# VectorE clears 44 columns of a spare tile before its other work

### What does this kernel compute?

```python
shift = silu(conv4(x, conv_w) + conv_b)
r, k = split(shift @ in_proj_w.T)
u = sigmoid(x @ ch_gate_w0.T @ ch_gate_w1.T + ch_gate_b1) * x
sel, tau = softplus(mg[..., :M]), sigmoid(mg[..., M:])   # mg = shift @ mem_gate_w.T + mem_gate_b
k = k / max(norm(k), 1e-12) * sel ** tau
def step(S, inp):
    S = exp(g_t)[..., None] * S + k_t[..., None] * u_t[:, None, :]    # g = -sel * tau
    return S, SCALE * einsum('bm,bmd->bd', r_t, S)
x = layernorm(x + o + shift * residual_weight)
# second layer: best cluster of 8, best tile in it, its 16 columns
u = clip((x_slice - mn) / (mx - mn + 1e-08), 0.0, 1.0 - 1e-06)
delta = (b + s * x_local) * output_scale[tile_idx][:, None]
x = layernorm(x + (x + out))                             # out holds delta in the chosen columns
```

### What was edited?

After VectorE's first clear has been waited for, it clears the 44 columns of a new tile `spare`, one column to an instruction. Nothing reads the tile, and no semaphore is attached. The tile's declaration stands between `sg` and `key_u`, 176 bytes in each partition.

```diff
             sg = sb("sg", [P, NB, T], F16)
+            spare = sb("spare", [P, 44])
             key_u = sb("key_u", [P, CPG], U32)
...
                 v.memset(xT[0][:, :, 0:HIST], 0.0).then_inc(s_cv, 1)
                 dve.wait_ge(s_cv, 1)
 
+                for c in range(44):
+                    v.memset(spare[:, c:c + 1], 0.0)
+
                 def bias_parts():
```

### What does the profiler show before the change?

One profiled execution on the slowest core, in us unless ns is written; L12 is line 12 of the kernel. 1 busy time (PEld: TensorE's weight loads), 2 busy tenths in 40 slices (PEclk: granted clock), 3 DMA queues, 4 the chain that ended last, 5 costly groups with the idle time before them and its releaser, 6 DMA issues. The chain is left out here.

```text
span 1335.8 us, 31641 instructions
## 1 busy us (share of the span) xinstructions
PE 1105.5 (83%) x9278; PEld 754.2 (56%) x9278; DVE 1083.8 (81%) x2741; ACT 1026.4 (77%) x1868; POOL 823.7 (62%) x1647
## 2 busy tenths in 40 slices
PE   5889999898989898989989898989898998745520
PEld 4657666665757566666666566657575665421000
DVE  4789988787888787868888787878887887988874
ACT  4869888797878797878888786878787995524763
POOL 3145767675766566766656566756666676434675
PEclk9889999998999899999999998999899999755555
DMA  4122222221222222222222222213122225658999
GB/s 138 37 97 102 102 100 102 96 101 56 108 72 93 79 100 101 100 101 100 100 100 100 100 100 99 99 52 108 68 94 83 100 100 196 226 192 347 412 419 372
DMA packets 63711, 175.38 MB, mean 131 GB/s; under 512 B 11435, under 2 KB 22643, under 8 KB 63606
## 3 DMA queue, kind: packets, MB, share of 16 engines
q1 hardware_dynamic: 52118, 149.33, 30.3%
q10 hardware_dynamic: 5984, 23.07, 4.2%
q0 software_dynamic: 5504, 1.94, 1.1%
HBM read 69.06 MB, written 101.04 MB: 127 GB/s over the span
## 5 line engine op out<-in xcount | busy, mean ns | idle before, releaser
L1293 DVE SCALAR_TENSOR_TENSOR acc<-xT_all,cw_sb,acc 128x256 f32<-128x256 f32 x768 | 328.3, 495 | 1.3 <-ACT acc L924 1.3
L877 ACT ACT_TABLE_LOAD x130 | 166.8, 1283 | 4.6 <-POOL ident L1656 2.3
L608 PE MATMUL PR<-shT,w_rk_sb 128*64 128x128 f32 x2048 | 133.5, 286 | 18.0 <-ACT shT L933 18.0
L608 PEld LDWEIGHTS PR<-shT,w_rk_sb 128*64 128x64 f32 x2048 | 120.9, 144 | 42.4 <-ACT shT L933 31.0
L566 PE MATMUL OB<-th_all,AT 128*128 128x512 f32 x256 | 137.7, 665 | 1.0 <-ACT y_all L914 1.0
L528 PE MATMUL WKB<-w_sb,tS 128*128 128x512 f32 x256 | 136.4, 615 | 1.9 <-ACT th_all L902 1.9
L1750 POOL TENSOR_TENSOR nm<-ysum,consts 128x1 f32<-128x1 f32 x62 | 40.9, 660 | 157.0 <-ACT y_all L914 157.0
L924 ACT ACTIVATE acc<-xT_all,cb_sb,cw_sb 128x256 f32<-128x256 f32 x256 | 132.6, 591 | 3.7 <-DVE xT_all L1279 3.7
L1710 POOL TENSOR_TENSOR X<-bb 128x64 f32<-128x64 f32 x224 | 83.0, 377 | 83.4 <-DVE bb L1392 82.1
L951 ACT ACTIVATE sg<-TS,bet,gam 128x256 f16<-128x256 f32 x256 | 129.2, 557 | 6.3 <-PE TS L496 6.3
L516 PE MATMUL PR<-xT_all,w_sb 128*128 128x256 f32 x512 | 134.1, 386 | 0.0
(11 more groups left out here) (267 smaller groups left out, 2738.0 us busy)
## 6 DMA issues: line engine op xcount, KB each, us to landing
xin_all<-in_x SPq DMA_DIRECT2D x32, 1024.0 KB, 4.8
y_ring<-y_all SPq DMA_DIRECT2D x32, 1024.0 KB, 4.1
y_scratch<-y_all SPq DMA_DIRECT2D x32, 1024.0 KB, 6.1
own<-y_scratch SPq DMA_DIRECT2D x5, 2048.0 KB, 17.3
rows<-y_scratch SPq DMA_DIRECT2D x4, 2048.0 KB, 11.9
out<-rows ACTq DMA_DIRECT2D x8, 1024.0 KB, 17.4
out<-own ACTq DMA_DIRECT2D x6, 1024.0 KB, 17.6
RX<-RE SPq DMA_DIRECT2D x128, 32.2 KB
```

What stands on the lines that cost most here:

```text
L608: i = pe.matmul(PR[chunk_rows(c), (at + n) * CH:(at + n + 1) * CH], w[:, blk, n * M:(n + 1) * M], shT[:, blk, chunk_cols(c)], start=(opens ...
L877: nc.scalar.add_instruction(mybir.InstLoadActFuncSet(name=nc.get_next_instruction_name(), act_func_set_id=which))
L1293: v.scalar_tensor_tensor(acc[:, blk, :], xT[b][:, blk, i:i + T], cw_sb[:, blk, i:i + 1], acc[:, blk, :], ALU.mult, ALU.add).then_inc(e_con ...
```

### What were the times without the change?

| | before |
|---|---|
| median of 3 runs | 1341.54 us (1329.0 to 1345.28) |
| profiled execution | 1337.59 us |
| its span | 1335.8 us |
| granted TensorE clock, mean | 0.905 |
| busy TensorE / VectorE / ScalarE / GpSimd | 1105.5 / 1083.8 / 1026.4 / 823.7 us |
| instructions of VectorE | 2741 |
| queue q14, kind instruction | 84 packets, 0.69 MB |

### Did it help?

The edit saved 4.1% of the run time.

| | before | after |
|---|---|---|
| median of 10 runs | 1328.95 us (1327.22 to 1345.28) | 1278.07 us (1276.82 to 1281.44) |
| profiled execution, its span | 1337.59, 1335.8 us | 1279.57, 1277.5 us |
| ratio after to before, 95% interval | | 0.9594 (0.9558 to 0.963) |

The kernel became 4.1% faster by the ratio, and 50.9 us by the medians. The ratio compares the fast runs of both kernels and so isn't the quotient of the two medians, 0.962. The first table's median of 3 runs, 1341.54 us, had lain high; ten runs put the kernel before at 1328.95. Its profiled execution lay 8.6 us above that median.

A forecast was written before the change was run, and what follows sets the result against it. TensorE was taken to carry the group loop's time, with all engines falling behind VectorE once per iteration. From 1341.5 us, 21.6 us (1.8 us, 12 times) was subtracted, giving about 1320 us, range 1304 to 1343 us.

The forecast's parts named there:

- the clears cost nothing: Ahead of VectorE's bias copies: 44 clears of about 0.08 us, 3.5 us together, fit into 4.39 us of idle time.
- the hole is code loading at the branch back: VectorE's 4.82 us wait at the loop's first instruction is two code blocks loaded in turn; 56.9 us over 12 iterations.
- one load of the two stays in the way: At VectorE's branch back, the moved head lies inside the second block, so only one of two loads is saved.
- what the second load costs: At VectorE's branch back, the second code load takes 1.8 us, 12 times; saving it gives 21.6 us.
- the start of the sum: Time of the whole kernel before, from which the saving was subtracted: 1341.5 us.
- the hole is passed on to all engines: Once per loop iteration all engines fall behind VectorE; ScalarE passes on 40.8 of 56.9 us, so the whole saving should count.
- The rival named: At VectorE's branch back both loads stay and moved boundaries add about 1 us per iteration: about 1354 us; no separate chance.

### Why was the prediction wrong?

The prediction was 1320 us with a range of 1304 to 1343, and a chance of 0.62 for a change within 2%; it came out at 1278.07 us, 4.1% faster. The mechanism was found, but its effect was taken for less than half of what it is.

**The main cause.** VectorE's loop body is 278 instructions of 64 bytes, and code comes in blocks of 128. In the kernel before, the body's first entry (its head) was the last instruction of a block, and the body reached over four blocks, 1 + 128 + 128 + 21. At each of the 12 branches back the first two blocks were no longer held, and VectorE stood 4.7 us (56.9 us in all). The clears move the loop by 44 instructions into three blocks, which stay held: no hole in 12, and 24 packets of code where there were 84. With 8 clears instead of 44 the kernel took 1279.32 us; with all 44 behind the loop 1330.06 us; with 128, a whole block, 1330.64 us.

**Right: the clears cost nothing.** They were to fit into 4.39 us of idle time at the start. They took 1.15 us, not the estimated 3.5 us: a clear of one column is 0.026 us when it stands in a row with others.

**Right: the hole is code loading at the branch back, with the head just ahead of a block boundary, and two loads one after the other.** With 116 clears, where the head isn't the last of its block, only one load is waited for: 28.9 us in 12 holes, 2.4 us each.

**Wrong, the step that failed: that one load of the two stays in the way.** The prediction looked at where the head would lie and not at whether the whole body then fits into what the engine holds. It does, so no load is left. Priced by the runs, that is the way from 1296.35 us (116 clears, head 13 ahead of a boundary, four blocks, one load waited for) to 1279.39 us (100 clears, head 29 ahead, three blocks, no hole), 17.0 us.

The Trainium skill (Runtime: NRT & Kernel Launch, Instruction fetch mechanics), which the prediction cites, names the condition that it didn't work out: a load is forced only where the branch's target is outside what is held. By its 32 KiB of held code a body of 278 times 64 bytes, 17.8 KB, can fit whole. The traces agree: in the kernel after, one q14 packet is moved from 240 to 1040 us. They differ from the page in the block, which the page gives as 16 KiB: VectorE's packets are 8192 bytes, and a shift by 128 instructions brings the loss back, so 8 KiB holds here. Four such blocks make 32 KiB, which fits what was seen: a body over three blocks and the one behind it load nothing, a body over four and the one behind it load five packets in each iteration. No run varied the body's length, so that four blocks are held is argued, not shown.

**Wrong in size: what the second load costs.** The prediction put it at 1.8 us in each iteration, 21.6 us in 12; 1.8 us is the time from the second packet to VectorE's start. From two loads (1330.64 us with 128 clears) to one (1296.35 us with 116) it is 34.3 us, 2.9 us in each of 12. The hole itself shrinks by 56.2 - 28.9 = 27.3 us, 2.3 us each. The two packets of the kernel before stand 2.6 us apart, and with a single one VectorE still starts only 2.1 us after it, so what goes is nearer to the time between the packets. The rest of the price is mostly TensorE's clock. The profiled executions of these two kernels differ by 29.6 us in their spans (1324.5 and 1294.9; the first lay 4.4 us below its kernel's median). With 128 clears the clock fell behind 9 of 12 holes, and an iteration in which it fell took 70.1 to 70.5 us against 69.3 to 69.6 where it stayed at 1.00: 0.8 us, about 7 us in all. With 116 clears it never fell, and an iteration took 67.4 us, so without the clock the longer hole cost 2.0 us each time, about 24 us in 12.

**Wrong at the start of the sum.** It began at 1341.5 us, the median of three runs; ten runs gave 1328.95. These 12.6 us, the 17.0 of the load that doesn't stay and 34.3 - 21.6 = 12.7 of the other make up the 42 us between 1320 and 1278.

**Right: the hole is passed on to all engines.** In the profiled executions VectorE went from the loop's first start (172.7 and 172.8 us) to its start behind the last hole in 850.5 us before and to the same point in 792.4 us after. That is 58.1 of the 58.3 us between the two spans. A usual iteration lost 70.07 - 65.97 = 4.1 us of its 4.7 us hole; two of 74 us each lost another 4, which is why this execution lay above the median.

**The rival named** (both loads stay, with more waits, 1354 us) didn't come: one block in hand is enough to start, as the run with 116 clears shows.

### What carries over to other kernels?

Where an engine stands for microseconds at a loop's first instruction with nothing to wait for, and the instruction queue moves packets in the hole, count the engine's instructions in the body and find the block boundaries; a few idle instructions ahead of the loop can be worth per cents. A change that adds or drops a few instructions of an engine ahead of a hardware loop can gain or lose 50 us by this alone, so two variants should be compared only after the code traffic inside their loops has been seen to be the same. When a loop is moved, ask whether the whole body fits into the held blocks, not only where its head lies: here three blocks did and four didn't.

### What did the runs show of the hardware that was not expected?

- For a body of 278 instructions on VectorE the time has three levels, by the shift of its code: 1278 to 1279 us (shifts of 8, 44, 100), 1296 us (116) and about 1330 us (128, and 0 with the 44 clears behind the loop; the kernel before had medians of 1328.95, 1333.61 and 1336.41 us in three sets of runs). Shifts of 8 and 100 differ by 0.07 us.
- One load of 128 instructions of code keeps VectorE waiting 2.4 us, two 4.7 us; the two packets are never moved together but stand about 2.6 us apart (594.8 and 597.4 us in the kernel before).
- The kernels with two loads scatter more: the runs of the kernel before go from 1324.55 to 1353.48 us, those of the kernel with 44 clears from 1276.82 to 1281.44, with 116 clears from 1296.06 to 1297.05. In the profiled execution before, two iterations of 74 us are part of it; what sets them off isn't shown.
- A single hole of 4 to 5 us without a reason in the profile stays in all kernels, in VectorE's written-out tail (line 1443 of the kernel before: 5.3 us; 4.0 us after). A code packet moves in it too (at 1131.5 us of the kernel before), behind heavy data traffic; its cause was not tested.
- Behind a hole of 4.6 to 5.0 us TensorE's granted clock over the next 20 us was mostly lower: 0.91 behind six, 0.83 behind five and 1.00 behind one in the kernel before, and 1.00 behind three of 12 with 128 clears. Behind all twelve holes of 2.4 us it was 1.00.
